# Softmax sums of block-sparse attention: ones matmuls replaced by accumulating DMAs, and row maxima over two PSUM banks in two double buffers

**Trace summary.** One profiled execution on the slowest core, in us unless ns is written; L12 is line 12 of the kernel. 1 busy time (PEld: TensorE's weight loads), 2 busy tenths in 40 slices (PEclk: granted clock), 3 DMA queues, 4 the chain that ended last, 5 costly groups with the idle time before them and its releaser, 6 DMA issues. The chain is left out here.

```text
span 3266.3 us, 52620 instructions
## 1 busy us (share of the span) xinstructions
PE 3136.1 (96%) x18656; PEld 2174.2 (67%) x18656; DVE 2073.7 (63%) x5630; ACT 1352.6 (41%) x3047; POOL 1735.2 (53%) x1059
## 2 busy tenths in 40 slices
PE   7999999799999999999999999999879999999997
PEld 5888888555555555555555555555469999988886
DVE  7677765566666666666666666666435555555554
ACT  3222222156666566656666666666611111111121
POOL 2222222258887787878787878788812222222221
PEclk9999999799999999999999999999989999999998
DMA  5333332413212222222122221231152332222221
GB/s 177 117 125 126 117 110 84 124 30 81 64 34 71 73 57 59 60 68 67 51 57 67 74 64 37 68 80 38 55 186 85 88 84 78 78 78 78 78 78 39
DMA packets 214054, 260.03 MB, mean 80 GB/s; under 512 B 48160, under 2 KB 131616, under 8 KB 213792
## 3 DMA queue, kind: packets, MB, share of 16 engines
q1 hardware_dynamic: 213792, 256.68, 27.2%
HBM read 165.85 MB, written 90.24 MB: 78 GB/s over the span
## 5 line engine op out<-in xcount | busy, mean ns | idle before, releaser
L1019 ACT ACTIVATE probs<-ps_s 128x512 f32<-128x512 f32 (+3 forms) x2368 | 954.9, 500 | 472.3 <-PE ps_s L1131 466.1
L959 POOL TENSOR_TENSOR total<-total,probs 128x2048 f32<-128x2048 f32 (+6 forms) x288 | 809.4, 2811 | 33.1 <-POOL total L959 2.7
L1131 PE MATMUL ps_s<-qp,kp 97*128 97x512 f32 (+3 forms) x2368 | 778.6, 378 | 7.9 <-ACT probs L1019 3.9
L1131 PEld LDWEIGHTS ps_s<-qp,kp 97*128 97x128 f32 x2368 | 423.8, 191 | 383.9 <-ACT probs L1019 176.0
L1065 DVE CUSTOM_DVE_ANT_0 masked<-ps_d,mask_diag 128x512 bf16<-128x512 f32 (+2 forms) x678 | 427.3, 635 | 207.8 <-PE ps_d L1110 203.7
L1110 PE MATMUL ps_d<-kp,qp 96*128 96x512 f32 (+3 forms) x1360 | 514.9, 386 | 29.7 <-DMA ident_sb<-ident_dram 16.6
L1149 PE MATMUL ps_o<-probs,v_a 128*32 128x512 f32 (+6 forms) x4736 | 481.5, 494 | 21.8 <-POOL probs L935 13.1
L1068 DVE TENSOR_REDUCE part_max<-ps_d 128x1 f32<-128x512 f32 (+4 forms) x606 | 344.4, 572 | 112.2 <-PE ps_d L1110 103.5
L1345 POOL TENSOR_TENSOR rstd<-var_eps,minus_half_f 128x1 f32<-128x1 f32 x96 | 52.9, 551 | 549.9 <-DVE var_eps L1417 549.9
L1110 PEld LDWEIGHTS ps_d<-kp,qp 96*128 96x128 f32 x1360 | 260.9, 193 | 110.7 <-DVE part_max L1065 41.7
L329 POOL TENSOR_TENSOR swapped<-swapped,cos_sin 128x512 f32<-128x512 f32 x80 | 128.9, 1611 | 351.4 <-DVE swapped L418 351.4
(11 more groups left out here) (131 smaller groups left out, 5172.5 us busy)
## 6 DMA issues: line engine op xcount, KB each, us to landing
qp<-q_hi SPq DMA_DIRECT2D x128, 256.0 KB, 3.8
xin<-x_dram SPq DMA_DIRECT2D x32, 512.0 KB, 4.0
q_hi<-hi SPq DMA_DIRECT2D x64, 256.0 KB, 2.0
q_lo<-lo SPq DMA_DIRECT2D x64, 256.0 KB, 2.4
qp<-q_lo SPq DMA_DIRECT2D x64, 256.0 KB, 4.5
o_all<-o_sb SPq DMA_DIRECT2D x64, 256.0 KB, 2.2
ctx_t<-o_all SPq DMA_DIRECT2D x32, 512.0 KB, 6.2
inv<-inv_sums SPq DMA_DIRECT2D x128, 128.0 KB, 5.9
```

The costliest lines, as they stand in the source:

```text
L959: pool.tensor_tensor(into[:, :, start:end], into[:, :, start:end], probs[gs % 4][:, :, start:end], ALU.add).then_inc(added, 1)
L1019: last = act.activation(probs[gs % 4][:, h, start:end], ps_s[tile % 3][:, start:end], ACT.Exp)
L1131: mm = pe.matmul(ps_s[tile % 3][:, start:end], kp[w // UPB % 2][0:3 * HD + 1, key * P:(key + 1) * P], qp[w % 4][0:3 * HD + 1, h, start:end ...
```

**Old kernel.**

| | before |
|---|---|
| time, median of 3 runs | 3270.24 us (3265.52 to 3275.29) |
| the profiled execution's own time | 3268.0 us |
| its span | 3266.3 us |
| granted TensorE clock, mean of the span | 0.984 |
| busy: PE / DVE / ACT / POOL | 96% / 63% / 41% / 53% |
| attention (from about 590 to about 2375 us), PE / DVE / ACT / POOL between 1200 and 1500 us | 98% / 68% / 61% / 81% |

**Reference program.**

```python
q = _rope(q, cos, sin); k = _rope(k, cos, sin)
bmask = (kb <= qb) & ((qb - kb < LOCAL_BLOCKS) | ((kb + 1) % VERT_STRIDE == 0))  # blocks of 64, 16, 8
scores = jnp.einsum('bqhd,bkhd->bhqk', q, k) * SM_SCALE
scores = jnp.where(mask[None, None], scores, jnp.finfo(scores.dtype).min)
probs = jax.nn.softmax(scores, axis=-1)
ctx = jnp.einsum('bhqk,bkhd->bqhd', probs, v).reshape(B, S, HIDDEN)
```

**Modification.** The slots that TensorE summed with ones (now MOVED) are added in SBUF by DMAs that GpSimd issues: the first of a unit copies its probabilities into the buffer `moved`, the later ones accumulate onto it, one after the other. At the end of the unit one more ones matmul takes `moved` beside the running sum. The plan of which slot is summed how is rearranged. The bank of the sums is gone: the sums of a unit go through the ring of the maxima, which now has two buffers of two banks (1024 columns) each. A chunk is the whole 1024-column window of one head and tile, reduced with its mask in one instruction; the 64-column edge blocks of four heads are one chunk of their own. The mask is bf16, and the splitting of later weights goes in 48 smaller jobs where it had 32.

```diff
-def max_segments(tile):
+def window_of(tile):
-    if tile < LT:
-        start, pieces = 0, []
-        while end - start > 0:
-            width = (end - start) % 512 or 512
-            pieces.append((start, width))
-            start += width
-        return pieces
-    start = (tile - LT) * P + BLOCK
-    return [(start, BLOCK)] + [(start + BLOCK + i * 512, 512) for i in range(2)]
+    start = max(end - LT * P, 0)
+    return start, end
...
-def bank_width(tile, seg):
-    return width + BLOCK if seg == 0 and has_vertical(tile) else width
+def edge_blocks(unit):
+    tile = unit * TPG
+    return 0 if tile < LT else 1 + has_vertical(tile)
...
-TAKEN, POOLED, WEIGHED = "first of the sum", "added by GpSimd", "summed by TensorE"
+TAKEN, POOLED, MOVED = "first of the sum", "added by GpSimd", "added by a DMA"
-    [[((4,), TAKEN)], [((0,), TAKEN)], [((1,), POOLED)], [((2,), WEIGHED)], [((5,), POOLED)], [((3,), WEIGHED)],
+    [[((4,), TAKEN)], [((0,), TAKEN)], [((1,), MOVED)], [((2,), POOLED)], [((3,), MOVED)], [((5,), POOLED)],
      [((6,), POOLED)], [((7,), POOLED)]],
-    [[((8,), TAKEN)], [((4,), TAKEN)], [((7,), POOLED)], [((5,), WEIGHED)], [((3,), POOLED)], [((6,), WEIGHED)],
-     [((9, 0), POOLED)], [((10, 1), WEIGHED)], [((11, 2), POOLED)]],
-    [[((12,), TAKEN)], [((11,), TAKEN)], [((7,), POOLED)], [((8,), WEIGHED)], [((9,), POOLED)], [((10,), WEIGHED)],
-     [((13, 4), POOLED)], [((3,), WEIGHED)], [((14, 5), POOLED)], [((15, 6), WEIGHED)]],
+    [[((8,), TAKEN)], [((4,), TAKEN)], [((5,), MOVED)], [((7,), POOLED)], [((6,), MOVED)], [((9, 0), POOLED)],
+     [((3,), MOVED)], [((10, 1), POOLED)], [((11, 2), POOLED)]],
+    [[((12,), TAKEN)], [((11,), TAKEN)], [((8,), MOVED)], [((7,), POOLED)], [((9,), MOVED)], [((13, 4), POOLED)],
+     [((10,), MOVED)], [((14, 5), POOLED)], [((3,), MOVED)], [((15, 6), POOLED)]],
...
+    CHUNKS = [[(tl, h) for tl in range(TPG) for h in (*range(QPG), *([None] if edge_blocks(u) else []))]
+              for u in range(UPB)]
-    JOBS = 4 * KC
+    JOBS = 6 * KC
...
+    for w in range(UNITS - 1):
+        items_in[phase0[w + 1] + 1].append(("sum", w, 0))
+    items = prelude + [item for phase in items_in for item in phase] + [("sum", UNITS - 1, 0)]
...
+        moved = context.parts[:].bitcast(F32).rearrange("p a k c -> p (a k c)").rearrange("p (h s) -> p h s", h=QPG)
...
+        staged = sb("staged", [P, 512])
-        mask_diag, mask_edge = sb("mask_diag", [P, 512]), sb("mask_edge", [P, 2 * BLOCK])
-        masked = [sb(f"masked{i}", [P, 512], BF16) for i in range(2)]
-        ps_m = [context.ps_d[:, 0:512], context.ps_d[:, 512:1024], ps("ps_m2")[:]]
+        mask = sb("mask", [P, LT * P], BF16)
+        masked = [sb(f"masked{i}", [P, LT * P], BF16) for i in range(2)]
+        ps_m = [context.ps_d, ctx.enter_context(nc.psum_tensor("ps_m1", [P, 1024], F32))]
-        ps_o, ps_sum = ps("ps_o"), ps("ps_sum")
+        ps_o = ps("ps_o")
...
         def free_ring(eng, i):
-            if i >= 3:
-                what, w, c = items[i - 3]
+            if i >= 2:
+                what, w, c = items[i - 2]
                     eng.wait_ge(reduced, chunk0[w] + c + 1)
+                elif what == "row":
+                    eng.wait_ge(row_done, w + 1)
-                    eng.wait_ge(row_done, w + 1)
+                    eng.wait_ge(sum_done, w + 1)
...
+        def job_of(w):
+            return w // UPB * 3 + w % UPB - 1 if w % UPB else None
         def job_at(k):
-            w = unit_of[k]
-            return w // 2 if w % 2 == 1 and w // 2 < JOBS and k == phase0[w] + 1 else None
+            return job_of(unit_of[k]) if k == phase0[unit_of[k]] + 1 else None
...
+                elif role == MOVED:
+                    pool.wait_ge(exp_done, (gs + 1) * QPG)
+                    if fix0[gs + 1] > fix0[gs]:
+                        pool.wait_ge(fix_done, fix0[gs + 1])
+                    if moved_by[gs] == moved_by[slot0[w]] + 1:
+                        if w > 1:
+                            pool.wait_ge(weighed, phase0[w] + 2)
+                        pool.dma_start(moved, probs[gs % 4][:]).then_inc(moved_in, 16)
+                    else:
+                        pool.wait_ge(moved_in, (moved_by[gs] - 1) * 16)
+                        pool.dma_start(moved, probs[gs % 4][:], accum_op=ALU.add).then_inc(moved_in, 16)
...
-                act.activation(sum_sb[:], ps_sum[:], ACT.Copy).then_inc(sum_done, 1)
+                act.activation(sum_sb[:], ps_m[number["sum", w, 0] % 2][:, 0:TG], ACT.Copy).then_inc(sum_done, 1)
...
-                    if slots[gs - 4][3] != WEIGHED:
+                    if slots[gs - 4][3] == MOVED:
+                        act.wait_ge(moved_in, moved_by[gs - 4] * 16)
+                    else:
...
-                tl, h, seg = CHUNKS[w % UPB][c]
-                tile = (w % UPB) * TPG + tl
-                width = bank_width(tile, seg)
-                diag = seg == len(max_segments(tile)) - 1
-                edge = tile >= LT and seg == 0 and not edge_is_vertical(tile)
-                into = part_max[:, h * TPG + tl, seg:seg + 1]
-                bank = ps_m[number["chunk", w, c] % 3][:, 0:width]
+                u = w % UPB
+                tl, h = CHUNKS[u][c]
+                n_edge = edge_blocks(u)
+                bank = ps_m[number["chunk", w, c] % 2]
+                of_head = part_max[:].rearrange("p (h t) s -> p h t s", t=TPG)
-                if diag or edge:
+                if h is None:
+                    dve.reduce_max(of_head[:, :, tl, 1:1 + n_edge],
+                                   bank[:, 0:QPG * n_edge * BLOCK].rearrange("p (h s k) -> p h s k", h=QPG, k=BLOCK),
+                                   AX.X).then_inc(reduced, 1)
+                else:
+                    start, end = window_of(u * TPG + tl)
                         dve.wait_ge(reduced, chunk0[w] + c - 1)
-                    mask = mask_diag[:, 512 - width:512] if diag else mask_edge[:, 2 * BLOCK - width:2 * BLOCK]
-                    dve.tensor_tensor_reduce(masked[c % 2][:, 0:width], bank, mask, 1.0, NEG,
-                                             ALU.add, ALU.max, into).then_inc(reduced, 1)
-                else:
-                    dve.reduce_max(into, bank, AX.X).then_inc(reduced, 1)
-                if c == len(CHUNKS[w % UPB]) - 1:
-                    n_seg = len(max_segments((w % UPB) * TPG))
+                    dve.tensor_tensor_reduce(masked[c % 2][:, 0:end - start], bank[:, 0:end - start],
+                                             mask[:, LT * P - (end - start):LT * P], 1.0, NEG, ALU.add, ALU.max,
+                                             part_max[:, h * TPG + tl, 0:1]).then_inc(reduced, 1)
+                if c == len(CHUNKS[u]) - 1:
                     dve.wait_ge(reduced, chunk0[w] + c + 1)
+                    if n_edge:
+                        tiles = sum(not edge_is_vertical(u * TPG + t) for t in range(TPG))
+                        dve.memset(of_head[P // 2:P, :, 0:tiles, n_edge], NEG).then_inc(edges_off, 1)
+                        dve.wait_ge(edges_off, w // UPB * 2 + u - 1)
-                    dve.tensor_reduce(neg_max[w % 2][:], part_max[:, :, 0:n_seg], AX.X, ALU.max,
+                    dve.tensor_reduce(neg_max[w % 2][:], part_max[:, :, 0:1 + n_edge], AX.X, ALU.max,
...
             def chunk(w, c):
-                tl, h, seg = CHUNKS[w % UPB][c]
+                tl, h = CHUNKS[w % UPB][c]
-                start, width = max_segments(tile)[seg]
+                start, end = window_of(tile)
-                bank = ps_m[number["chunk", w, c] % 3]
+                bank = ps_m[number["chunk", w, c] % 2]
-                lhs = qp[w % 4][0:3 * HD, h, tl * P:(tl + 1) * P]
-                if seg == 0 and has_vertical(tile):
-                    vert = (VERT - 1) * BLOCK
-                    step = start - vert
-                    rhs = k[0:3 * HD, vert:vert + 2 * step].rearrange("p (a b) -> p a b", a=2)[:, :, 0:BLOCK]
-                    mm = pe.matmul(bank[:, 0:2 * BLOCK], lhs, rhs, start=True, stop=True)
-                else:
-                    mm = pe.matmul(bank[:, 0:width], lhs, k[0:3 * HD, start:start + width],
-                                   start=True, stop=True)
+                query = lambda h: qp[w % 4][0:3 * HD, h, tl * P:(tl + 1) * P]
+                if h is not None:
+                    for first in range(start, end, 512):
+                        last = min(first + 512, end)
+                        mm = pe.matmul(bank[:, first - start:last - start], query(h), k[0:3 * HD, first:last],
+                                       start=True, stop=True)
+                    mm.then_inc(chunk_done, 1)
+                    return
+                vert, edge = (VERT - 1) * BLOCK, start - BLOCK
+                for h in range(QPG):
+                    if has_vertical(tile):
+                        step = edge - vert
```

(106 more changed lines are left out.)

31 lines of the change are left out of this document (13 added, 18 removed).

**Estimate beforehand.** The prediction took TensorE to bound the attention, busy 294 of 300 us. A net -96 us of its matmuls and +45 us of waits summed to about -50 us, giving 3220 us, range 3150 to 3300.

**After the run.** The kernel now needs 5.8% more time.

The changed kernel takes 3464.15 us (median of 4 runs, 3450.97 to 3466.36) against 3269.52 us: ratio 1.0585, 95% interval 1.0554 to 1.0617. The prediction was 3220 us, 3150 to 3300.

A forecast was written before the change was run, and what follows sets the result against it.

The forecast's parts named there:

- TensorE is the limit: In the attention, TensorE was taken to bound the time, busy for 294 of 300 us.
- 146 us of matmuls go, 50 come back, net -96 us: On TensorE, ones matmuls over probabilities go (about 146 us), second sets in 48 units add 50 us: about -96 us.
- Nearly half the gain goes into waits: In the attention, ScalarE's waits for DMAs and GpSimd, and the two-buffer ring, were to take back 45 us.
- GpSimd's additions stay about as they are.: GpSimd's additions were to stay about unchanged, its idle time leaving about 1.6 us for each of 144 DMA issues.
- A transfer takes about 8 us, which is tight.: A 1 MB transfer takes about 8 us, behind one 4.3 us addition; its probabilities buffer is rewritten about 10 us later.
- The strongest other way: Accumulating DMAs land later, each of 144 slots stalls the exponents by over 1 us, near 3330 us; slower had chance 0.24.
- The ring with only two buffers: The ring, now also holding sums and rows, was to share in the waits taking nearly half the gain.

**Why the prediction was wrong.**

The main cause: the accumulating DMAs cost more than the ones matmuls that they replace. They free TensorE, but other engines then wait for them, and TensorE for those. Left out of the changed kernel, together with the ones matmuls over what they add up, they gave back 165 us (3464 to 3299 us). Put in place of the ones matmuls in the kernel before, they saved nothing in any setting tried: 36 us slower with the change's order of steps in both (3345 to 3381 us), 104 us slower in an order that spreads GpSimd's additions (3270 to 3374 us), and 63 us slower with GpSimd's masks ahead of its additions and a fifth buffer of probabilities (3272 to 3335 us). The second cause is the new order of the steps, which alone made the kernel before 74 us slower (3345 us).

How the loss is shared out depends on the order in which the parts are added. With the ones matmuls left out first: -67 us (3203 us), the ring of two double buffers with joined chunks and sums through it +17 (3220 us), the new order +79 (3299 us), the DMAs with the second ones matmul that they need +165 (3464 us). With the order first: +74 (3345 us), the DMAs in place of the ones matmuls +36 (3381 us), the ring +83 (3464 us). DMAs and order cost on both ways; the ring's share stays open.

- **"TensorE is the limit", 146 us of matmuls go, 50 come back, net -96 us.** The work was counted about rightly, its worth was not. Leaving out 146 us of matmuls gave only 67 us, and putting 150 us of matmuls with zero weights into the changed kernel cost only 21 (leaving out the second ones matmul was worth 40 of its 50). Where TensorE is busy 98% of the time, work that is taken away leaves room that other engines' waits fill, as idle time or as a lower granted clock: with neither ones matmuls nor DMAs for these slots, the attention took 1677 us with 66 us of idle time at a clock of 0.96 in the old ring, and 1677 us with 107 us of idle time at 0.99 in the new one. The clock was left out of the sum altogether. Over the span it went from 0.984 to 0.943 in the changed kernel, 145 us of the loss by that account. How one gap came to cost more than its length is in the trace: TensorE stood for 1.6 us, and behind it came 10 us at a granted clock of about 0.66, in which eight matmuls took 1.94 us that took 1.06 at full clock. Other gaps left the clock at 1.00, and that the 145 us would come back with the clock alone is not shown.
- **"Nearly half the gain goes into waits", +45 us.** This is the term that failed. Idle time of TensorE grew by 148 us and the clock took 145 more, 293 in place of 45. TensorE's waits for GpSimd's masks grew by 58 us, for ScalarE's probabilities by 46 and for VectorE's maxima by 39 (between 620 and 2350 us).
- **"GpSimd's additions stay about as they are."** In sum they did (795 us for 809), but their order did not, and the forecast did not look at it. In one unit of four, two additions of 4.3 us with their masks now stand one behind the other, and in another three shorter ones where two stood; GpSimd comes late with the next mask, and TensorE waits for it. This is the order that cost 74 us without any DMA. Spreading the additions again gave 111 us in the changed kernel, and only 7 us in the kernel before with DMAs.
- **A transfer takes about 8 us, which is tight.** The accumulating ones landed in 7.6 us (median of 96), so the size was right, but by luck: it was doubled from a plain transfer of 512 KB, and a plain copy of 1 MB took 4.7 us. "Tight" was too slow. ScalarE waited 77 us for the accumulating DMAs, and 0.9 us for the 48 plain copies among them. With plain copies throughout the changed kernel took 82 us less, with transfers of a 32nd of the bytes 81, and with a fifth buffer of probabilities 70. So the bytes count only through the landing, that is, through the time until a buffer may be written again. The second ones matmul accounts for about 40 us. Some 43 us are left, if the parts add, for issues and waits in GpSimd's order, which no run tried apart: 144 issues hold GpSimd for 112 us, and in the kernel before with DMAs, masks first and a fifth buffer TensorE still waited 47 us for masks (5 us with ones matmuls), though ScalarE waited only 3.5 us for DMAs.
- **The strongest other way, stalls of over 1 us behind each of the 144 DMAs and 3330 us,** had the direction and the engine right. The direct stalls were fewer and longer, 27 with 78 us in all; what it left out is the order of the additions, and the idle time and clock behind the stalls.
- **The ring with only two buffers** was feared, and its price depends on what surrounds it: 17 us without DMAs and with the additions spread, 83 us with DMAs in the change's order, -21 us with DMAs and the additions spread, 11 us with masks first and a fifth buffer besides. TensorE's waits for VectorE's maxima do not explain this, for they are 45 us in the changed kernel and 51 us with the additions spread. The bf16 mask and the 48 smaller jobs went with the ring in each of these runs. Why order, ring and DMAs do not simply add is not explained by any run.

**What to carry to other kernels.**

Where TensorE is nearly full, price a matmul that is taken away by leaving it out in a run: here 146 us were worth 67, and idle time and a lower granted clock came in its place. Parts of a change need not add: the ring cost 83 us beside one order of steps and won 21 beside another. An engine that works in order and makes something urgent (masks) beside something slow (additions) must not get two slow pieces in a row; look at the order, not at its sum of busy time (here 74 us at an unchanged sum). A DMA that replaces compute has to land before its source buffer is needed, so compare its landing time with the buffers' cycle before the bytes or the bandwidth.

**What the runs showed of the hardware.**

In the changed kernel an accumulating transfer of 1 MB within SBUF, 128 rows of 8 KB, landed in 7.6 us (median of 96, 6.8 to 13.1), where a plain copy of the same bytes took 4.7 us (median of 48, 4.5 to 8.2). In the run with 64 columns per row, 32 KB, the two took 2.2 and 1.8 us. One issue on GpSimd took 868 ns with accumulation and 603 ns without:

```profile
L980 POOL DMA_DIRECT2D ctx_parts<-probs x87 | 75.5, 868 | 31.9 <-ACT probs L1048 17.7 <-POOL probs L951 6.4 <-DMA ctx_parts<-probs 5.3
...
L977 POOL DMA_DIRECT2D ctx_parts<-probs x44 | 26.5, 603 | 79.0 <-PE ps_d L1201 42.4 <-PE ps_m L1201 30.9 <-ACT probs L1048 3.5
```

In the run where VectorE adds up the probabilities, its addition of two 128x512 float32 tiles in SBUF took 1386 ns and its copy of one 1274 ns, while its masked maximum over 1024 columns from PSUM took 1219 ns there; whether GpSimd's additions beside it are the reason was not tried.
